# A four-stage graph network: the node one-hots compare with a column in PSUM instead of a per-partition scalar in SBUF

## The edit

A column of PSUM, `rowS`, gets a copy of the partition numbers once, after the setup. `one_hot_nodes` compares the index row with that column, broadcast along the free dimension, as a `tensor_tensor`; before it was a `tensor_scalar` with the column in SBUF as its scalar.

```diff
         facP = sm[:, 3 * P:3 * P + 4]
+        rowS = sm[:, 3 * P + 4:3 * P + 5]
...
             link(V.tensor_copy(iotaS, iotaF[:, :]))
+            link(V.tensor_copy(rowS, iotaP[:, :]))
...
             def one_hot_nodes(j, to):
 
                 v.wait_ge(l_rel[j % 2], relT[j % 2].next(16))
-                V.tensor_scalar(to[:, j % 2, :], relrow[:, j % 2, :], iotaP[:, 0:1], None,
+                V.tensor_tensor(to[:, j % 2, :], relrow[:, j % 2, :], rowS.to_broadcast([P, CH * P]),
                                 ALU.is_equal).then_inc(hot_rdy, 1)
```

## The program it belongs to

```python
# 6250 nodes with 64 features; 200000 edges, sorted by dst
x = LN(x + attention_with_edge_features(x))     # stage 0: softmax over the edges of each dst, sum
x = LN(x + dot_attention(elu(dot_attention(x))))  # stage 1: 4 heads, twice
    # e = (ft[src] * ft[dst]).sum(-1) / 4;  softmax of e over dst;  sum of ft[src] * a over dst
x = LN(x + spline_conv(spline_conv(x)))         # stage 2: mean over dst of mixed rows of src
h = x @ W.T                                     # stage 3: the sum goes the other way, to src
x = LN(x + segment_sum(h[dst] * nv[dst], src) + h * nv)
```

## Where the time went without the edit

| | |
|---|---|
| time, median of 3 runs | 14236.7 us |
| time of the profiled execution | 14262.18 us |
| its span | 14260.4 us |
| GpSimd (POOL) busy | 10303.7 us, 72%, 9743 instructions |
| TensorE (PE) busy | 8858.8 us, 62% |
| VectorE (DVE) busy | 5765.4 us, 40%, 11243 instructions |
| ScalarE (ACT) busy | 1097.7 us, 8% |
| mean granted TensorE clock | 0.524 of full speed |

### One profiled run, no edit

One profiled execution on the slowest core, in us unless ns is written; L12 is line 12 of the kernel. 1 busy time (PEld: TensorE's weight loads), 2 busy tenths in 40 slices (PEclk: granted clock), 3 DMA queues, 4 the chain that ended last, 5 costly groups with the idle time before them and its releaser, 6 DMA issues.

```text
span 14260.4 us, 168526 instructions
## 1 busy us (share of the span) xinstructions
PE 8858.8 (62%) x41027; PEld 8407.7 (59%) x41028; DVE 5765.4 (40%) x11243; ACT 1097.7 (8%) x2759; POOL 10303.7 (72%) x9743
## 2 busy tenths in 40 slices
PE   2666656677777577777677776677776544444442
PEld 2555555566666576666566666666666444444442
DVE  2443333454544344445433333333334333333334
ACT  1222221000000000000000000000000000000000
POOL 4777773777774777775577777677776688888885
PEclk9655555555555555555555555555555555555555
DMA  5333431222221222221222222222222444444444
GB/s 140 75 74 79 90 78 36 47 56 53 50 50 38 51 50 51 56 54 39 48 53 53 53 53 50 52 53 53 53 53 46 70 70 69 70 71 70 71 71 112
DMA packets 950725, 876.77 MB, mean 61 GB/s; under 512 B 566035, under 2 KB 686945, under 8 KB 946523
## 3 DMA queue, kind: packets, MB, share of 16 engines
q0 software_dynamic: 492512, 429.29, 20.6%
q1 hardware_dynamic: 458107, 446.49, 11.1%
HBM read 779.90 MB, written 95.10 MB: 61 GB/s over the span
## 4 chain that ended last, share of the span: by engine, by line
POOL 67%; issue 22%; PE 4%; DMA 3%; DVE 2%; SPq 0%; POOLq 0%; ACT 0%; ACTq 0%; DVEq 0%
POOL ring L531 36%; POOL sums L549 14%; POOL linN L531 12%; POOL hN L531 4%; DMA sums<-ring,idxb 2%; PE acc L745 2%; PE acc L720 1%; PE acc L816 0%; PE acc L713 0%; DMA big<-sums 0%; POOL big L518 0%; DVE hN L1401 0%; SPq L388 0%; DVE accS L1284 0%; SPq L389 0%
## 5 line engine op out<-in xcount | busy, mean ns | idle before, releaser
L531 POOL DMA_INDIRECT ring<-tabS,idxb x3232 | 3056.7, 946 | 1252.3 <-issue 984.8
L531 POOL DMA_INDIRECT ring<-tab,idxb x2496 | 2375.3, 952 | 1224.3 <-issue 760.1
L549 POOL DMA_INDIRECT sums<-ring,idxb x1616 | 2522.6, 1561 | 605.3 <-issue 440.3
L1141 DVE TENSOR_TENSOR hot<-sm,relC 128x1024 f32<-128x1024 f32 x1010 | 1236.5, 1224 | 3426.2 <-PE acc L760 2509.5
L756 PE MATMUL acc<-ring,hot 128*128 128x65 f32 x6464 | 1483.3, 421 | 1211.7 <-DMA ring<-tabS,idxb 1211.7
L756 PEld LDWEIGHTS acc<-ring,hot 128*128 128x128 f32 x6464 | 1409.2, 330 | 1286.9 <-issue 1286.9
L531 POOL DMA_INDIRECT linN<-tab,idxb x1776 | 1754.5, 988 | 541.6 <-issue 541.6
L745 PEld LDWEIGHTS acc<-msg,hot 128*128 128x128 f32 x9696 | 1979.5, 318 | 172.9 <-issue 172.2
L745 PE MATMUL acc<-msg,hot 128*128 128x68 f32 (+1 forms) x9696 | 2001.5, 406 | 126.3 <-DVE msg L1271 115.7
L816 PE MATMUL acc<-dstN,hot 128*128 x6464 | 1429.1, 423 | 498.5 <-DVE hot L1135 493.2
L884 PE MATMUL acc<-dstN,hot 128*128 x3232 | 741.5, 424 | 1574.2 <-DVE hot L1135 1574.2
(11 more groups left out here) (240 smaller groups left out, 6166.2 us busy)
## 6 DMA issues: line engine op xcount, KB each, us to landing
relrow<-rel_d SPq DMA_DIRECT2D x808, 256.0 KB
ring<-keyR_d SPq DMA_DIRECT2D x202, 512.0 KB, 4.9
efs<-eft_dram SPq DMA_DIRECT2D x202, 256.0 KB
ring<-tabS,idxb POOLq DMA_INDIRECT x3232
ring<-tab,idxb POOLq DMA_INDIRECT x2496, 2.5
linN<-tab,idxb POOLq DMA_INDIRECT x1776
sums<-ring,idxb POOLq DMA_INDIRECT x1616, 3.2
sums<-linN SPq DMA_DIRECT2D x16, 1568.0 KB, 17.5
```

Source lines behind the costliest of these rows:

```text
L531: pool.indirect_dma_start(slot(kind, j)[:, r, :], None, table, bass.IndirectOffsetOnAxis(ap=idxb[:, j, r:r + 1], axis=0)).then_inc(g_row[j ...
L549: pool.indirect_dma_start(sums_d[j * CH + r], bass.IndirectOffsetOnAxis(ap=idxb[:, j, r:r + 1], axis=0), sums_out[:, j, r * D:(r + 1) * D] ...
L1141: V.tensor_tensor(hot[:, j % 2, :].rearrange("p (s n) -> p s n", n=P), iotaS.unsqueeze(1).to_broadcast([P, CH, P]), relC[:, ds(k0, CH)].un ...
```

## Forecast, written ahead of the run

The prediction took GpSimd to bound every touched pass. It removed 110 us, about 10 of which stay, and added 10 us for longer compares: net 90 to 100 us, giving 14140 us, between 14105 and 14205.

## Timing with the edit

New time over old: 0.9925, so faster.

The kernel after took 14132.25 us, the median of 6 runs (14128.73 to 14133.74), against 14239.78 us of before on the same chip (6 runs). The ratio is 0.9925, with a 95% interval of 0.9912 to 0.9937: 107.5 us less.

The account below looks back on a forecast made before the run.

Parts of the forecast that it names:

- GpSimd bounds every pass that the change touches: In every touched pass: the chain of waits is 67% POOL and 22% issue, while VectorE is busy 40% of the span.
- the new compare takes 1.22 us and stretches nothing: Beside the gathers: the new compare behaves like the one-hots of edges, which read PSUM: 1.22 us, no stretched gather.
- 70 us off for the linN gathers of the dot passes: In dot attention: 59 ns removed from each of 2 x 592 gathers into linN, 70 us.
- 20 us off for the other gathers of the attention passes: In the three attention passes: the other gathers lose their excess over 946 ns, 4 to 11 ns each, some 20 us.
- 10 of them as the effect of other VectorE instructions: Of the 110 us removed in all, about 10 us belong to other VectorE instructions and stay.
- an estimated 20 us off in the last pass: In the last pass: 0.1 us off the 1561 ns scatters for each of 202 compares, 20 us.
- 10 us at the ends of the three attention passes: In each attention pass's last super-step, about ten longer compares come onto the path: 3 to 5 us, 10 in all.
- The way to the slower side: In the scoring loops: the longer compare isn't absorbed, 606 x 0.46 = 279 us added, about 14416 us; slower by over 0.2%: 0.06.

## Afterwards

### Why the prediction was right, and which terms were off

The main cause of the measured outcome: the old compare, a one-operand instruction (`tensor_scalar`) from SBUF to SBUF of 0.75 us, made GpSimd wait inside the indirect DMAs that it was issuing, and GpSimd is what the kernel waits for. The two-operand compare (`tensor_tensor`) with its column in PSUM takes 1.22 us and delays no gather. The slots of the gathered rows lie in three tensors, ring, linN and hN, and most gathers into linN are issued while VectorE scores, beside this compare. They went from 1005 to 944 ns in dot attention, and the scatters of the last pass from 1561 to 1543 ns. GpSimd's busy time fell by 131 us, 23 of them a drift of 2.4 ns on every one of its DMA instructions between the two executions, and the time by 107.5 us, from 14239.8 to 14132.3 us.

- The prediction said that GpSimd bounds every pass that the change touches. That was right. With every compare made twice, VectorE had 986 us more to do, and the kernel took 12 us more.
- It said that the new compare takes 1.22 us and stretches nothing. That was right (1220 ns; gathers 944 ns, whenever they start). It was forecast from the kernel's other 1.22 us compares, which read PSUM, without saying which property of them mattered, and they happened to share both. With the two-operand form but the column in SBUF the kernel took 14434 us; with the column in PSUM but the one-operand form 14228 us, as before. Both are needed.
- It took 70 us off for the linN gathers of the dot passes. That was right. Less the drift they lost 58 ns each, 68 us for 1184.
- It took 20 us off for the other gathers of the attention passes, and gave back 10 of them as the effect of other VectorE instructions. That was right in size. Less the drift, the linN gathers of the first pass lost 11 ns each (957 to 943, 592 of them, 7 us), those into hN 4 us in all, those into ring 3 us: 14 us. What stays is seen too: gathers into ring still take 948 ns beside 943 in the spline passes.
- It took an estimated 20 us off in the last pass. That was low. The scatters lost 29.8 us, 26 without the drift; with the old compare put back in that pass alone the kernel took 14155 us, 23 more.
- It added 10 us at the ends of the three attention passes. This is the term that was mis-sized: the traces show none of it. GpSimd's waits ahead of the passes summed to 731.8 us before and 729.2 us after. The mechanism exists: compares made twice, longer by 1.3 us each, brought 17 us of such waits. A growth by 0.46 us brought none that stands out from the 5 us by which single waits differ between executions.
- The way to the slower side was that the longer compare stands on the path of each scoring loop, 279 us. It did not come about: in the dot passes VectorE waited 183 us less for gathered rows, as much as its compares had grown, so the slack took it up.

The prediction's terms add up to 70 + 20 + 20 - 10 - 10 = 90 us, the low end of its 90 to 100, while its 14140 us stands for 97. Measured were 107.5. The terms that missed lie on the same side: 6 us too little removed in the last pass, 4 in the other gathers, and 10 us added that did not come. The mechanism was right, and the range held the result.

The Trainium skill, "SBUF — State Buffer", section "Who interferes with whom", says that `tensor_scalar` can enter a two-port mode in which it contends with GpSimd, that an instruction with two SBUF inputs contends with a GpSimd instruction that reads SBUF, and that one with at most one SBUF input outside the two-port modes does not. The runs here agree with all three as far as contention goes; the mode itself stands in no trace. Gathers into linN took 982 to 988 ns in the two kernels with the one-operand compare, 1062 with two SBUF operands, and 944 with one operand in PSUM, beside 943 undisturbed. The same section says that whoever issues first has the shared ports for its whole instruction and the other is blocked. The traces refine that. A gather that started 0.4 us ahead of the one-operand compare still lost 0.305 us, and one that started at the same moment 0.007 us, though the compare ran for 0.75. A compare that started 0.5 to 0.65 us into a gather took 0.89 us in the mean for 0.75 (35 of them from 2700 to 6500 us), and the gather nothing more. So who waits depends on how far the gather has come, and not on who started first.

### What to carry to other kernels

Where GpSimd issues indirect DMAs back to back and sets the time, the length of a VectorE instruction beside it matters less than whether its operands hold GpSimd up: compare the same DMA instruction in a pass with and without that neighbour, and multiply the excess by its count. An idle VectorE can pay for it with a form of 1.22 us for 0.75, but change form and place together: here the place alone gained nothing and the form alone cost 198 us. An excess of a few nanoseconds over many instructions needs a check against the drift between executions before it is counted as a gain.

### What the runs showed of the hardware that was not expected

- A two-operand instruction of VectorE with a [128, 1] column of SBUF, broadcast over 1024 elements, delays GpSimd's indirect DMAs more than the one-operand form does: a gather that starts 0.2 us into it loses 0.92 us. That one of the operands is a single column repeated does not spare GpSimd.
- The two forms block at different points of a gather. The two-operand one, with its column in SBUF, delays only gathers that start under it. The one-operand one also delays those that started 0.2 to 0.4 us before it (by 0.127 and 0.305 us), and those that start at the same moment least (0.007 us). Such an older gather ends 0.1 us after the compare does: at -0.4 the compare ends 1.15 us after the gather's start, and the gather takes 0.94 + 0.305 = 1.25 us. One that started 0.6 or 0.8 us before the compare lost nothing, though the compare ran through the rest of it; at 0.5 to 0.65 us the compare waits instead, and takes 0.89 us for 0.75. So for the one-operand form there is a second stretch of a gather, which it enters some 0.5 us after its start, that the two do not do at once. What the gather does there was not tested.
- With its scalar column in PSUM the one-operand compare disturbs GpSimd as with the column in SBUF: 982 ns for a gather into linN, beside 988, and a compare of 0.71 us in the mean, beside 0.70. The place of one column is not enough.
